# One block for the middle of a graph kernel, and another order of work in its layers

**Profiler page.** How to read it: one execution, slowest core, us unless ns; L and a number is a source line. 1 busy time by engine, 2 the same in 40 slices (tenths; PEclk the granted TensorE clock), 3 DMA queues, 4 the chain that set the end, 5 groups by cost and what they waited for, 6 DMA issues and landing times. The chain is left out here.

```text
span 2714.7 us, 47091 instructions
## 1 busy us (share of the span) xinstructions
PE 2507.0 (92%) x13266; PEld 2107.3 (78%) x13266; DVE 1631.2 (60%) x3868; ACT 1126.2 (41%) x2237; POOL 1267.0 (47%) x1681
## 2 busy tenths in 40 slices
PE   5999999999999999967699979799975899999997
PEld 4888888888888888856588867688864688888886
DVE  4555554554554554436455546455654798898886
ACT  2323223233233232223344424344433777777773
POOL 2445345444445453427322237222265767767762
PEclk9999999999999999988899989899987999999999
DMA  6333444334443334336577756677756444444441
GB/s 165 99 92 102 140 103 105 95 91 126 120 106 101 91 102 139 92 98 130 129 238 238 240 173 104 207 237 242 228 121 120 121 136 144 139 141 143 142 139 54
DMA packets 180049, 375.40 MB, mean 138 GB/s; under 512 B 84455, under 2 KB 84583, under 8 KB 176895
## 3 DMA queue, kind: packets, MB, share of 16 engines
q1 hardware_dynamic: 107968, 322.79, 39.1%
q0 software_dynamic: 72000, 51.68, 11.3%
HBM read 174.24 MB, written 220.21 MB: 145 GB/s over the span
## 5 line engine op out<-in xcount | busy, mean ns | idle before, releaser
L571 DVE SCALAR_TENSOR_TENSOR a_ztl<-a_ring,a_zb,a_zth 128x500 fp32r<-128x500 f32 x160 | 116.3, 737 | 348.3 <-ACT a_zth L484 348.3
L87 PE MATMUL l_pp<-w_self_h,l_hth 128*125 128x512 f32 x640 | 266.7, 417 | 0.6 <-DVE l_htl L883 0.6
L89 PE MATMUL a_ring<-a_xth,a_w_lo 128*128 128x500 f32 x640 | 254.1, 397 | 0.0
L89 PE MATMUL l_pp<-w_self_h,l_htl 128*125 128x512 f32 x640 | 253.8, 397 | 0.0
L87 PE MATMUL a_ring<-a_xth,a_w_hi 128*128 128x500 f32 x640 | 249.3, 390 | 4.2 <-issue 4.2
L88 PE MATMUL l_pp<-w_self_l,l_hth 128*125 128x512 f32 x640 | 253.0, 395 | 0.0
L506 ACT ACTIVATE a_gz<-a_ring 125x256 f32<-125x256 f32 x320 | 122.4, 382 | 306.0 <-PE a_ring L89 306.0
L88 PE MATMUL a_ring<-a_xtl,a_w_hi 128*128 128x500 f32 x640 | 249.2, 389 | 0.0
L888 DVE TENSOR_TENSOR l_pout<-l_pp,bias 125x512 f32<-125x512 f32 x160 | 110.7, 692 | 213.4 <-PE l_pp L89 213.4
L900 ACT ACTIVATE l_h<-l_pin,l_rnorm 125x512 f32<-125x512 f32 x160 | 115.7, 723 | 264.6 <-POOL l_rnorm L863 264.6
L861 POOL TENSOR_SCALAR l_floor<-l_ss 125x1 f32<-125x1 f32 x160 | 38.0, 237 | 395.0 <-DVE l_junk L875 395.0
(11 more groups left out here) (230 smaller groups left out, 7672.9 us busy)
## 6 DMA issues: line engine op xcount, KB each, us to landing
l_pin<-kept_p SPq DMA_DIRECT2D x80, 448.0 KB
kept_h<-l_h SPq DMA_DIRECT2D x80, 448.0 KB
kept_p<-l_pout SPq DMA_DIRECT2D x80, 448.0 KB
kept_xb<-in_x SPq DMA_DIRECT2D x20, 1000.0 KB, 6.3
kept_xb<-bp POOLq DMA_DIRECT2D x20, 1000.0 KB, 22.9
a_x<-in_x SPq DMA_DIRECT2D x20, 896.0 KB
kept_h<-a_xn SPq DMA_DIRECT2D x40, 448.0 KB
kept_p<-a_pout SPq DMA_DIRECT2D x40, 448.0 KB
```

Of the source, the lines that this page charges most:

```text
L87: pe.matmul(out, a_hi, b_hi, start=first, stop=False)
L89: return pe.matmul(out, a_lo, b_hi, start=False, stop=last)
L571: dve.scalar_tensor_tensor(zt[1][:, m, :], ring[m][:, 0:GT], zb[:, i, m:m + 1], zt[0][:, m, :].bitcast(F32), ALU.add, ALU.subtract).then_i ...
```

**Starting point.**

- median time: 2715.24 us
- profiled execution: its own time: 2716.54 us
- profiled execution: span: 2714.7 us
- PE busy: 2507.0 us (92%)
- DVE busy: 1631.2 us (60%)
- ACT busy: 1126.2 us (41%)
- POOL busy: 1267.0 us (47%)
- mean granted clock of PE: 0.967

**Reference program.**

```python
xn = layernorm(x)                          # x: 10000 x 512, float32
deg = maximum(segment_sum(1, dst), 1)      # 2500 edges, sorted by dst
h = xn
for l in range(3):
    h_neigh = segment_sum(h[src], dst) / deg
    rst = relu(h @ W_self[l] + h_neigh @ W_neigh[l] + b[l])
    h = rst / maximum(sqrt(sum(rst * rst)), 1e-12)
x = x + h + attention(xn)                  # linear attention by a D x D matrix
x = x + experts(layernorm(x))              # 8 small experts, 2 chosen
```

**Patch.** The six blocks become one; each former block is a function that returns its five engines' programs, and these are run one after the other on each engine. Each stage waits for what it needs of the stage before: a neighbour pass gathers once the rows h are stored and adds to p once p is stored. Buffers are allocated once and shared; the neighbour passes use the banks of PSUM that pass A's sums held. In the attention matrix, the loads of the edge columns and of the next-dst column have semaphores of their own, and the latter load is issued later. In the layers the lead of squares and rows goes from 3 and 2 tiles to 4 and 3, and VectorE does the squares at the end of its step.

```diff
-    SUM, NORM = 3, 2
+    SUM, NORM = 4, 3
 # layer, VectorE
     def body(s, j):
-        n, jn = s + SUM, (j + SUM) % J
-        if ok(n):
-            dve.wait_ge(p_in[jn // 2], 32 * (group(n, jn) + 1))
-            need(dve, ss_done, n - 1)
-            need(dve, h_done, n - J + 1)
-            dve.scalar_tensor_tensor(junk[:, jn % 2, :], pin[:, jn, :], 0.0, pin[:, jn, :], ALU.max, ALU.mult,
-                                     accum_out=ss[:, jn:jn + 1]).then_inc(ss_done, 1)
         if isinstance(s, int) and 0 <= s - (NT - 2 * J) < C:
             ahead.split_chunk_lo(dve, s - (NT - 2 * J))
         m = s + 1
         if ok(m):
             r = (j + 1) % 2
             dve.wait_ge(t_hi, m + 1)
             dve.tensor_tensor(ht[1][:, r, :, :]..., pt[r][:, 0:GT], ht[0][:, r, :, :]..., ALU.subtract).then_inc(t_lo, 1)
         if ok(s):
             dve.wait_ge(p_full, s + 1)
             need(dve, p_out[j // 2], 32 * group(s, j))
             dve.tensor_tensor(pout[:, j, :], pp[j % 2][0:PT, :], k.bias[0:PT, l, :], ALU.add).then_inc(p_done, 1)
+        n, jn = s + SUM, (j + SUM) % J
+        if ok(n):
+            dve.wait_ge(p_in[jn // 2], 32 * (group(n, jn) + 1))
+            need(dve, ss_done, n - 1)
+            need(dve, h_done, n - J + 1)
+            dve.scalar_tensor_tensor(junk[:, jn % 2, :], pin[:, jn, :], 0.0, pin[:, jn, :], ALU.max, ALU.mult,
+                                     accum_out=ss[:, jn:jn + 1]).then_inc(ss_done, 1)
 # layer, ScalarE (only NORM differs)
     def body(s, j):
         n, jn = s + NORM, (j + NORM) % J
         if ok(n):
             act.wait_ge(rnorm_done, n + 1)
             need(act, t_full, n - J + 1)
             need(act, h_out[jn // 2], 32 * group(n, jn))
             act.activation(h[:, jn, :], pin[:, jn, :], ACT.Relu, scale=rnorm[:, jn:jn + 1]).then_inc(h_done, 1)
         ...
         m = s + 1
         if ok(m):
             act.wait_ge(t_full, m + 1)
             need(act, p_full, m - 1)
             act.activation(ht[0][:, r, :, :]..., pt[r][:, 0:GT], ACT.Copy).then_inc(t_hi, 1)
 # layer, SyncE: the waits for all stores at its end go; the next stage has them
-            for i in range(2):
-                sp.wait_ge(h_out[i], 32 * G)
-                sp.wait_ge(p_out[i], 32 * G)
+    def rows_ready(pool):
+        for i in range(2):
+            pool.wait_ge(h_out[i], 32 * G)
+    def stored(pool):
+        for i in range(2):
+            pool.wait_ge(p_out[i], 32 * G)
 # neighbour pass, GpSimd
+        rows_ready(pool)
         for n in range(AHEAD):
             gather(n)
+        stored(pool)
         for s in range(-2, T):
             body(s, s % J)
 # the whole
+    with Pass(nc, "n") as w:
+        room = Room(w, acc, E)
+        m = attention_matrix(Part(w, "m"), k, arg, acc, m_hi, m_lo, N, E, room)
+        z0 = neighbours(Part(w, "z0"), k, arg, 0, N, E, room, m.rows_ready, m.stored, m.weights, m.start)
+        l1 = layer(Part(w, "l1"), k, arg, 1, N, E, room, z0.weights)
+        z1 = neighbours(Part(w, "z1"), k, arg, 1, N, E, room, l1.rows_ready, l1.stored, nothing, Start(nothing, l1.weights, nothing))
+        l2 = layer(Part(w, "l2"), k, arg, 2, N, E, room, z1.weights)
+        z2 = neighbours(Part(w, "z2"), k, arg, 2, N, E, room, l2.rows_ready, l2.stored, nothing, Start(nothing, l2.weights, nothing))
...
-            build_attention_matrix(nc, k, arg, acc, m_hi, m_lo, N, E)
-            for l in range(3):
-                build_neighbours(nc, k, arg, l, N, E)
-                if l < 2:
-                    build_layer(nc, k, arg, l + 1, N, E)
+            build_chain(nc, k, arg, acc, m_hi, m_lo, N, E)
```

More of the change, by code:

```diff
@@ L22 @@
 from contextlib import ExitStack
+from dataclasses import dataclass
 import numpy as np
@@ L153, in __init__ @@
         self.lo = [kept[1]] if kept else [w.sb(f"w{i}_lo", [P, C, D], F32R) for i in range(len(drams))]
-        self.raw = [w.sb(f"w_raw{i}", [P, C, D]) for i in range(min(2, len(drams)))]
+        self.raw = raw or [w.sb(f"w_raw{i}", [P, C, D]) for i in range(min(2, len(drams)))]
         self.loaded = [w.sem(f"w_loaded{i}") for i in range(len(self.raw))]
@@ L649, in _, with __init__, sb, sem @@
             groups(dve, body)
-def build_neighbours(nc, k, arg, l, N, E):
+@dataclass
+class Start:
+    scalar: object
+    tensor: object
+    vector: object
+@dataclass
+class Stage:
+    sync: object
+    gpsimd: object
+    scalar: object
+    tensor: object
+    vector: object
+    weights: object
+    rows_ready: object = None
+    stored: object = None
+    start: object = None
+class Part:
+    def __init__(self, w, name):
+        self.w, self.name = w, name
+        self.pool_waited, self.dve_waited, self.sp_waited = w.pool_waited, w.dve_waited, w.sp_waited
+    def sb(self, name, shape, dt=F32):
+        return self.w.sb(f"{self.name}_{name}", shape, dt)
+    def sem(self, name):
+        return self.w.sem(f"{self.name}_{name}")
+class Room:
+    def __init__(self, w, acc, E):
+        T, PE1 = E // PT, PT + 1
+        self.raw = [w.sb("w_raw", [P, C, D])]
+        shared = w.sb("shared", [P, 5 * C, D])
+        self.wv, self.wp, self.a, self.at, self.mf = (shared[:, i * C:(i + 1) * C, :] for i in range(5))
+        self.pin, self.h, self.pout = (shared[0:PT, i * J:(i + 1) * J, :] for i in range(3))
+        self.junk, self.z = shared[0:PT, 3 * J:3 * J + 2, :], shared[0:PT, 4 * J:5 * J, :]
+        self.ss, self.floor, self.rnorm = (w.sb(n, [PT, J]) for n in ("ss", "floor", "rnorm"))
+        self.ht = [w.sb(f"ht{i}", [P, 2, C, PT], F32R) for i in "hl"]
+        self.got = w.sb("got", [PT, T, D])
+        self.split = [w.sb(f"split{i}", [PT, 2, D], F32R) for i in "hl"]
+        self.same = w.sb("same", [PT, 2, PE1], F32R)
+        self.first_run = w.sb("first_run", [P, 2, PE1])
+        self.agg = w.sb("agg", [P, 2, C, PE1])
+        self.aggs = [w.sb(f"aggs{i}", [P, 2, C, PE1], F32R) for i in "hl"]
+        self.gathered = [w.sem(f"gathered{i}") for i in range(T)]
+        self.pagg, self.pz = acc[0:2], acc[2:4]
+        self.pt, self.pp = ([w.ps(f"{n}{i}") for i in range(2)] for n in ("pt", "pp"))
+def neighbours(w, k, arg, l, N, E, room, rows_ready, stored, weights_ready, start):
     T = E // PT
@@ L658, in build_neighbours @@
     AHEAD = 2 * J
[L659 to L702, removed]
-                if ok(n):
[L704 to L708, removed]
-                gather(n)
[L710 to L749, removed]
-                        for i in range(2):
[L751 to L796, removed]
@@ L799, in build_layer @@
-def build_layer(nc, k, arg, l, N, E):
+    ahead = Weights(w, [arg["L0_gnn_W_self"][l + 1]], kept=k.w_self, raw=room.raw) if l < 2 else None
+    got, split, same, first_run, agg, aggs, z = room.got, room.split, room.same, room.first_run, room.agg, room.aggs, room.z
+    pagg, pz = room.pagg, room.pz
+    gathered = room.gathered
+    split_hi, split_lo, same_done, first_done, sum_full, carry_zero, agg_done, agg_hi, agg_lo, z_full, z_done = (w.sem(n) for n in (
+        "split_hi", "split_lo", "same_done", "first_done", "sum_full", "carry_zero", "agg_done", "agg_hi", "agg_lo", "z_full", "z_done"))
@@ new lines, in neighbours, with ok, steps, sync @@
+    z_out = [w.sem(f"z_out{i}") for i in range(J)]
+    def ok(n):
+        return not isinstance(n, int) or 0 <= n < T
+    def steps(eng, body):
+        tile_steps(eng, body, -J, T, T // J, 1)
+    def sync(sp):
+        if ahead:
+            weights_ready(sp)
+            ahead.load(sp)
+        for r in range(J):
+            sp.wait_ge(z_out[r], 16 * (T // J))
+    def gpsimd(pool):
+        def gather(n):
+            pool.indirect_dma_start(out=got[:, n, :], out_offset=None, in_=k.hs[l][:, :],
+                                    in_offset=bass.IndirectOffsetOnAxis(ap=k.src[:, n:n + 1], axis=0)).then_inc(gathered[n], 16)
+        def body(s, j):
+            n = s + AHEAD + 2
+            if ok(n) and n >= AHEAD:
+                gather(n)
+            n, q = s, j
+            if ok(n):
+                pool.wait_ge(z_done, n + 1)
+                pool.indirect_dma_start(out=k.ps[l][:, :], in_offset=None, in_=z[:, q, :], compute_op=ALU.add,
+                                        out_offset=bass.IndirectOffsetOnAxis(ap=k.rows[:, n:n + 1], axis=0)).then_inc(z_out[q], 16)
+        rows_ready(pool)
+        for n in range(AHEAD):
+            gather(n)
+        stored(pool)
+        for s in range(-2, T):
+            body(s, s % J)
@@ new lines, in scalar, with body @@
+    def scalar(act):
+        def body(s, j):
+            n, jn = s + 2, (j + 2) % J
+            if ok(n):
+                act.wait_ge(gathered[n], 16 * (l + 1))
+                need(act, sum_full, n - 1)
+                act.activation(split[0][:, j % 2, :], got[:, n, :], ACT.Copy).then_inc(split_hi, 1)
+            if ahead and isinstance(s, int) and s >= T - C:
+                ahead.split_chunk_hi(act, s - (T - C))
+            n, r = s + 1, slot2(j + 1)
+            if ok(n):
```

(266 more changed lines are left out.)

246 lines of the change are left out of this document (114 added, 132 removed).

**Forecast.** Layers, bound by TensorE before at 3.21 us a tile, would be bound by a 4.39 us loop across VectorE, GpSimd and ScalarE. 2715 + 182 (layers) - 40 (joints 37, clock 3) = 2857, stated as 2858 us, range 2820 to 2905.

**After the run.** Run time went up by 5.2%.

The changed kernel takes 2855.28 us (median of four runs, 2852.37 to 2860.38), against 2713.92 us for the kernel before in the same comparison (its four runs: 2710.94 to 2718.05). The ratio is 1.0522, 95% interval 1.0501 to 1.0543: slower by 141 us.

The account below looks back on a forecast made before the run.

Parts of the forecast that it names:

- A loop within one tile, where the lead of squares over rows is one step and squares stand last: In the layers: pout, squares, floor and power, h, t_hi, t_lo, pout close within one tile; before, two tiles, hidden.
- Its length, 4.39 us, and 182 us in all: The layers' loop takes 4.39 us against 3.21: 1.18 us more for each of some 154 tiles, +182 us.
- 12.5 us gained at each of the joints from a layer to a neighbour pass: Ahead of two passes: gathers land while the layer ends, leaving some 2.5 us of VectorE work; about 12.5 us gained each.
- 1 to 2 us gained at each joint from a neighbour pass to a layer: At the two other joints, 1 to 2 us of barrier is saved.
- 9 us gained ahead of pass 0: At the joint ahead of neighbour pass 0, where TensorE had stood idle 14.9 us, 9 us is gained.
- TensorE's clock: 3 us back, or a fall in the layers: Clock, at half at the joints, may return sooner, 3 us; or it could fall in the idling layers, adding time.
- The other way, in which the layers keep their pace: 2675 us: The loop does not hold ScalarE or VectorE, layers stay at 3.21 us, joints alone count: 2675 us; faster given 0.06.

**Why the prediction was right, and where it was off.**

The main cause of the measured slowdown is a loop through three engines that the new order of work closes within a single tile of the layers: VectorE adds the bias, takes the squares; GpSimd takes maximum and power; ScalarE makes the row and only then copies the transposed tile; VectorE subtracts, and only then adds the next bias. The squares stand last in VectorE's step and run only one step ahead of the row that needs them. The distance from one tile to the next rose from 3.213 to 4.286 us, and the two layers from 527.2 to 697.2 us, 170 us more, while everything else gained 25.8 us. With squares and rows put back to their old leads and place inside the one block, the kernel took 2686.46 us and the layers 263.7 and 263.9 us. With the row alone put back by one step, from three tiles ahead to two, it took 2686.25 us.

- **A loop within one tile, where the lead of squares over rows is one step and squares stand last.** Right, and tied to exactly that pair. The squares keep their cyclic place on VectorE, as forecast, and it is the row, one step earlier on ScalarE, that closes the loop. Old leads with squares last still took 2860.74 us, at 4.288 us a tile; squares first with the new leads took 2687.08 us at 3.219; squares last with one more step of lead took 2686.25 us at 3.217. With the 0.22 us maximum on GpSimd left out of the layers, the distance fell to 3.948 us and the layers by 54.7 us, which only an operation in the loop can do.
- **Its length, 4.39 us, and 182 us in all.** The mechanism was right, the size a little high: 4.286 us and 170 us. In layer 1 of the changed kernel the links, start to start, measure: pout to the row 2.46 us on average, 2.38 to 2.59 (2.50 was taken), row to copy 0.63 (0.65), copy to subtraction 0.60 (0.62), subtraction to pout 0.60 (0.62). They sum to the measured distance; each of the four terms was taken a little long.
- **12.5 us gained at each of the joints from a layer to a neighbour pass.** Measured 11.5 and 10.3 us; right in kind, high by 1 to 2 us. The first sum came 3.3 and 3.0 us after the last pout, not 2.5, and ahead of pass 2 there had been 13.4 us to gain from and not 14.9. The reason given, that rows are stored three tiles ahead, was not needed: with rows two tiles ahead in the one block the first sums came 3.0 and 3.1 us after the last pout.
- **1 to 2 us gained at each joint from a neighbour pass to a layer.** Measured 3.2 and 1.3 us.
- **9 us gained ahead of pass 0.** This step failed in its sum: the stretch from the attention stage's first load to the first sum became 2.7 us longer (43.49 against 40.80 us). The joint itself gave its 9 us: from the split of W_neigh, where the stage's end begins, to the first sum it took 8.94 us instead of 17.98. But the step took it that the attention stage would reach that point when it did before, and it came 11.7 us later, 34.55 us after the first load instead of 22.82. In the changed kernel the first eight gathers of pass 0 are issued while that stage still loads its small columns. SyncE was held for 19.23 us at the issue that broadcasts the edges' dst, where it had been 1.43 us, and the weights went out behind it. With the gathers put off until the edge columns were done, that issue took 7.38 us, the split came after 24.80 us, and the joint stayed at 8.95 us: the early gathers cost 9.7 us and bought nothing here. What holds the other 2.0 us stays open; the stage's loads also go out in another order.
- **TensorE's clock: 3 us back, or a fall in the layers.** The 3 us came in size: the neighbour passes are 1.1, 1.7 and 0.4 us shorter, with a mean granted clock of 0.95, 0.96 and 0.96 where it was 0.94, 0.93 and 0.95. At the start of passes 1 and 2, behind an idle time of about 3 us in place of 13 to 15, the granted clock of the first 4 us is 0.72 and 0.75 where it was 0.50; it then falls to 0.50 (1.2 GHz) all the same and, as before, is at 1.00 (2.4 GHz) 12 us after the first sum. That the clock alone makes the passes shorter was not tried. The fall in the layers did not come: the granted clock is 1.00 through layer 1 from 1350 us on, though TensorE is busy only 75 to 85% of most stretches of 10 us.
- **The other way, in which the layers keep their pace: 2675 us.** With the layers back at their pace the one block took 2686.46 us, 24 us under the kernel before beside it, where 40 had been put down for joints and clock; the stretch ahead of pass 0 is most of the difference.

The total came out nearer (2855.28 against 2858 us) than its terms, and that is luck: the loop was put 12 us too long and the gains 14 us too high, and the two errors cancelled.

From 1400 to 1560 us, inside layer 1, TensorE's busy share fell from 100 to 81%, and what the DMA engines moved from 239 to 179 GB/s, with no engine fuller than before. The Trainium skill, Perfetto Trace Analysis, section Roofline, says that a kernel whose matmul and HBM utilization are both low is latency-bound, by stalls or dependencies. The trace agrees in direction only, as 81% is not low: both fell together, and the wait that ends last is a dependency.

**What to carry to other kernels.**

In a pipeline of in-order engines, moving an operation one step ahead moves what it waits for ahead of everything behind it in that engine's program. Write the programs side by side and follow each wait once around: the sum of the links, divided by the number of tiles that the loop spans, is a floor under the pace, whatever the busy shares say; here one step more or less of lead of the row was 169 us, and an operation of 0.22 us on an engine that was 19% busy was worth 54.7 us. A second step between an operation and the one that needs it opens the loop again. Work started early on DMA is not free either: look at which small loads of the stage before it will share the engines with, and whether the stage behind is waiting for it at all.

**What the runs showed of the hardware.**

In the changed kernel eight indirect gathers of 125 rows of 2 KB, issued by GpSimd from 1198.5 to 1210.6 us, went with a DMA share (busy time of the DMA engines over the span, which the profile here puts above 1) of 1.10 and 1.11 in the windows 1200 to 1205 and 1205 to 1210 us (0.79 and 0.94 with the gathers put off), and the next-dst column (2500 words) was first used 20.8 us after its issue. With the gathers put off it was first used 9.5 us after its issue, and the issue behind it (the edges' dst, broadcast to 128 partitions), on another engine than the gathers', fell from 19.23 to 7.38 us. The Trainium skill, DMA: Bandwidth & Descriptors, section Issuing engines are not separate DMA queues, says that DMAs of all issuing engines run on the same 16 DMA engines and interleave; the trace agrees, as gathers of one engine put off the loads of another. The runs show more: the gathers also held SyncE itself at an issue, for 11.9 of its 19.23 us, and with it every load behind in its program. By which step of the issue they do so is not shown.
